# The first attention of a two-layer block: one folded value-output weight per head and five blocks of 128 keys

## What was changed

The value weights and the output weights of each head are multiplied once, before the first step, into a 128x128 matrix per head (`VW`), as was done for keys and queries. The values of a step are then eight products of the context with these, and their sum over heads and keys, weighted by the shares, is the attention's output: the outputs of single heads, their copy and the product with `Wout` go. The 8 x 77 keys are laid out as five blocks of 128 rows: four hold the first 64 keys of two heads each, the fifth the last 13 keys of all eight heads in slots of 16, padded with zeros. So GpSimd's multiplication by the reciprocal is in two parts and writes to another buffer (`PN0`), there are five transposes, and the output is one sum of five products. The value product is made as two products of 64 keys into the halves of one bank, and eight products of 32 columns of weights into four strips of rows in bank 6. The parts behind it move to one step earlier, and the order of the parts within a step is another one.

```diff
-    HD0 = H0 * DH0
+    BODY, SLOT = P // 2, P // H0
+    REST = J - BODY
+    ROWS0 = (H0 // 2 + 1) * P
+    assert 0 < REST <= SLOT and CW == BODY + 3 * SLOT
...
-    LAST_LAG_A, LAST_LAG_B, LAST_LAG_C = 7, 6, 17
+    LAST_LAG_A, LAST_LAG_B, LAST_LAG_C = 6, 6, 17
...
-    PICK_LAG = 11
+    PICK_LAG = 10
...
-    SCATTER_STEPS = 24
-    assert ROUTE0 <= COUNT_AT and SCATTER_AT < ROUTE0 + TURN and SCATTER_AT % 2 == 0
...
-                wait_free(sp, s["V0_mm"], 2 * k - 6)
+                wait_free(sp, s["V0_mm"], 4 * k - 12)
...
                 rooted(t)
                 if (b := t.at(3)) is not None:
+                    p = t.par(3)
+                    pv = P0[p].rearrange("q (h j) -> q h j", h=H0)
+                    share = rd0[p].rearrange("q (h o) -> q h o", o=1)
                     pool.wait_ge(s["rd0_made"], b + 1)
-                    pv = P0[t.par(3)].rearrange("q (h j) -> q h j", h=H0)
-                    g.tensor_tensor(pv, pv, rd0[t.par(3)].rearrange("q (h o) -> q h o", o=1).to_broadcast([P, H0, J]),
-                                    ALU.mult).then_inc(s["P0_made"], 1)
-                if (b := t.at(7)) is not None:
+                    wait_free(pool, s["PT0_mm"], 2 * (b - 1))
+                    g.tensor_tensor(PN0[p][:, 0:H0 * BODY].rearrange("q (h j) -> q h j", h=H0), pv[:, :, 0:BODY],
+                                    share.to_broadcast([P, H0, BODY]), ALU.mult).then_inc(s["P0_made"], 1)
+                    g.tensor_tensor(PN0[p][:, H0 * BODY:].rearrange("q (h j) -> q h j", h=H0)[:, :, 0:REST], pv[:, :, BODY:J],
+                                    share.to_broadcast([P, H0, REST]), ALU.mult).then_inc(s["P0_made"], 1)
+                if (b := t.at(6)) is not None:
                     pool.wait_ge(s["xn2_made"], b + 1)
-                    g.tensor_copy(XN[:, bass.ds(b, 1), :].rearrange("q o d -> q (o d)"), xn2[t.par(7)]).then_inc(s["XN_kept"], 1)
-
+                    g.tensor_copy(XN[:, bass.ds(b, 1), :].rearrange("q o d -> q (o d)"), xn2[t.par(6)]).then_inc(s["XN_kept"], 1)
+
+            pool.wait_ge(s["PN0_cleared"], 2)
...
-            for k in range(2):
+            for k in range(4):
+                folded = T0 if k < 2 else VW
                 act.wait_ge(s["t0_mm"], k + 1)
-                cp(T0[:, 4 * k:4 * k + 4, :].rearrange("p h d -> p (h d)"), PS[:, k, :], "t0_cp")
+                cp(folded[:, k % 2 * 4:k % 2 * 4 + 4, :].rearrange("p h d -> p (h d)"), PS[:, k, :], "t0_cp")
...
                     act.wait_ge(s["S0_sub"], b + 1)
-                    wait_free(act, s["PT0_mm"], 2 * (b - 1))
+                    wait_free(act, s["P0_made"], 2 * (b - 1))
                     A.activation(P0[t.par(3)], S0[t.par(3)], ACT.Exp, scale=DH0 ** -0.5).then_inc(s["exp0"], 1)
-                if (b := t.at(5)) is not None:
-                    act.wait_ge(s["OT0_mm"], b + 1)
-                    wait_free(act, s["Y0_mm"], b - 1)
-                    cp(OT0[t.par(5)], PS[:, 4, :], "OT0_cp")
-                if (b := t.at(1)) is not None:
-                    act.wait_ge(s["xT1_mm"], b + 1)
-                    wait_free(act, s["S0_mm"], b - 1)
-                    A.activation(xT1[t.par(1)], PS[:, 3, 0:D], ACT.Identity, bias=beta[:, 0:1],
-                                 scale=gamma[:, 0:1]).then_inc(s["xT1_cp"], 1)
-                if (b := t.at(7)) is not None:
-                    act.wait_ge(s["xT2_mm"], b + 1)
-                    wait_free(act, s["lg_mm"], b - 1)
-                    cp(xT2[t.par(7)], PS[:, 5, 0:D], "xT2_cp")
-                if (b := t.at(3)) is not None:
-                    p = t.par(3)
-                    act.wait_ge(s["V0_mm"], b + 1)
-                    wait_free(act, s["OT0_mm"], b - 1)
-                    cp(V0[p], PS[0:J, 2, :], "V0_cp")
                 if (b := t.at(0)) is not None:
 
                     half, width = t.ring(0, 2), H0 // 2 * 2 * J
                     act.wait_ge(s["KA_mm"], b + 1)
                     wait_free(act, s["S0_mm"], b - half - 2)
                     cp(KA[t.ring(0, 4) // 2][:, half * width:(half + 1) * width].rearrange("p (k w) -> p k w", k=2),
-                       PS[:, 6:8, 0:HB0 * J], "KA_cp")
+                       PS[:, 6:8, 0:SIDE], "KA_cp")
+                if (b := t.at(6)) is not None:
+                    act.wait_ge(s["xT2_mm"], b + 1)
+                if (b := t.at(1)) is not None:
+                    act.wait_ge(s["xT1_mm"], b + 1)
+                    wait_free(act, s["S0_mm"], b - 1)
+                    A.activation(xT1[t.par(1)], PS[:, 5, 3 * D:], ACT.Identity, bias=beta[:, 0:1],
+                                 scale=gamma[:, 0:1]).then_inc(s["xT1_cp"], 1)
+                if (b := t.at(6)) is not None:
+                    wait_free(act, s["lg_mm"], b - 1)
+                    cp(xT2[t.par(6)], PS[:, 5, 0:D], "xT2_cp")
+                if (b := t.at(3)) is not None:
+                    p = t.par(3)
+                    wait_free(act, s["Y0_mm"], b - 1)
+                    act.wait_ge(s["V0_mm"], 2 * b + 1)
+                    cp(V0[p][:, 0:H0 * BODY], PS[:, 2, :], "V0_cp")
+                    act.wait_ge(s["V0_mm"], 2 * b + 2)
+                    cp(V0[p][:, H0 * BODY:], PS[:, 6, SIDE:SIDE + P], "V0_cp")
                 if (b := t.at(4)) is not None:
-                    for q in range(2):
-                        act.wait_ge(s["PT0_mm"], 2 * b + q + 1)
-                        wait_free(act, s["OT0_mm"], b - 1)
-                        cp(PT0[t.par(4)][:, q * HB0 * P:(q + 1) * HB0 * P], PS[0:J, 2 + q, :], "PT0_cp")
+                    p = t.par(4)
+                    wait_free(act, s["Y0_mm"], b - 1)
+                    act.wait_ge(s["PT0_mm"], 2 * b + 1)
+                    cp(PT0[p][:, 0:H0 * BODY], PS[:, 3, :], "PT0_cp")
+                    act.wait_ge(s["PT0_mm"], 2 * b + 2)
+                    cp(PT0[p][:, H0 * BODY:], PS[:, 7, SIDE:SIDE + P], "PT0_cp")
...
-                if (b := t.at(7)) is not None:
-                    p = t.par(7)
-                    dve.wait_ge(s["rsa_made"], b + 7)
+                if (b := t.at(6)) is not None:
+                    p = t.par(1)
+                    dve.wait_ge(s["rsa_made"], b + 6)
                     wait_free(dve, s["xT2_mm"], b - 1)
                     wait_free(dve, s["XN_kept"], b - 1)
-                    normed_a(xn2[p], res(b), mva[p][:, 2:4], rsa[p][:, 1:2], "xn2_made")
-                if (b := t.at(6)) is not None:
-                    dve.wait_ge(s["Y0_mm"], b + 1)
-                    V.scalar_tensor_tensor(res(b), PS[:, 4, 0:D], tg[:, 0:1], res(b), ALU.mult,
-                                           ALU.add).then_inc(s["x1_made"], 1)
+                    normed_a(xn2[t.par(6)], res(b), mva[p][:, 2:4], rsa[p][:, 1:2], "xn2_made")
                 if (b := t.at(2)) is not None:
                     sv = PS[:, 0:2, 0:HB0 * J].rearrange("q k (h j) -> q k h j", j=J)
                     dve.wait_ge(s["S0_mm"], b + 1)
@@ -923,16 +933,20 @@
                     V.tensor_tensor(S0[t.par(2)].rearrange("q (k h j) -> q k h j", k=2, j=J), sv,
                                     mx0.rearrange("q (k h o) -> q k h o", k=2, o=1).to_broadcast([P, 2, HB0, J]),
                                     ALU.subtract).then_inc(s["S0_sub"], 1)
+                if (b := t.at(5)) is not None:
+                    dve.wait_ge(s["Y0_mm"], b + 1)
+                    V.scalar_tensor_tensor(res(b), PS[:, 4, 0:D], tg[:, 0:1], res(b), ALU.mult,
+                                           ALU.add).then_inc(s["x1_made"], 1)
                 if (b := t.at(0)) is not None:
                     dve.wait_ge(s["x_loaded"], b * 16 + 16)
                     gather_a(res(b), st1, "stats1", "agg1", b)
-                if (b := t.at(6)) is not None:
+                if (b := t.at(5)) is not None:
                     dve.wait_ge(s["x1_made"], b + 1)
...
-            pe.wait_ge(s["t0_cp"], 2)
+            for odd in range(2):
+                for k in range(H0 // 2):
+                    h = 2 * k + odd
+                    last = mm(PS[:, 2 + odd, k * D:(k + 1) * D], wvT[:, h * D:(h + 1) * D], woH[:, h * D:(h + 1) * D])
+                last.then_inc(s["t0_mm"], 1)
+            pe.wait_ge(s["t0_cp"], 4)
...
-                if (b := t.at(5)) is not None:
-                    p = t.par(5)
-                    pe.wait_ge(s["PT0_cp"], 2 * b + 2)
-                    wait_free(pe, s["x1_made"], b)
-                    for h in range(H0):
-                        rows = slice(h % 2 * DH0, (h % 2 + 1) * DH0)
-                        last = mm(PS[rows, 4, h // 2 * P:(h // 2 + 1) * P],
-                                  V0[p][:, h * DH0:(h + 1) * DH0], PT0[p][:, h * P:(h + 1) * P])
-                    last.then_inc(s["OT0_mm"], 1)
 
                 def keys_through(bank):
 
@@ -1355,66 +1365,75 @@
                                 pe.wait_ge(s["ctx_loaded"], b * 8 + 16)
                             wait_free(pe, s["KA_cp"], b)
```

(136 more changed lines are left out.)

2 lines of the change are left out of this document (1 added, 1 removed), and 2 rows, old and new, of the table _INS.

## The computation

```python
# x (64, 128, 128), media (64, 77, 128), Wq (128, 512), Wkv (128, 1024), Wout (512, 128), all float32
def _L0_xattn_ref(x, media, gamma, beta, Wq, Wkv, Wout):
    xn = _layernorm(x, gamma, beta)
    q = xn @ Wq
    kv = media @ Wkv
    k, v = jnp.split(kv, 2, axis=-1)
    # q, k and v are cut into 8 heads of 64; q is scaled by 64 ** -0.5
    sim = jnp.einsum('bhid,bhjd->bhij', q, k)
    attn = jax.nn.softmax(sim, axis=-1)
    out = jnp.einsum('bhij,bhjd->bhid', attn, v)
    out = out.transpose(0, 2, 1, 3).reshape(b, n, INNER)
    return out @ Wout

x = x + tanh(g_xattn[0]) * _L0_xattn_ref(_layernorm(x), ctx_1024, ...)
x = x + tanh(g_ffn[0]) * _L0_ffn_ref(_layernorm(x), ...)    # 16 experts, the best two of each token
x = x + tanh(g_xattn[1]) * _L1_xattn_ref(_layernorm(x), ctx_1024, ...)   # 16 heads of 8
x = x + tanh(g_ffn[1]) * _L1_ffn_ref(_layernorm(x), ...)    # one fp8 product
```

## The kernel as it stood

| what | us |
|---|---|
| median of 3 runs | 1138.06 |
| the profiled execution's own time | 1141.47 |
| its span in the trace | 1139.7 |
| TensorE, matmuls busy | 1021.4 |
| TensorE, weight loads busy | 844.8 |
| VectorE busy | 830.3 |
| ScalarE busy | 586.2 |
| GpSimd busy | 617.0 |

### Its profile

The page is one execution under the profiler, slowest core; times in us unless marked ns, Lnnn a source line. Parts: engine busy times, 40 slices in busy tenths (PEclk is TensorE's granted clock), DMA queues, the critical chain, the costliest instruction groups (busy, mean ns, idle before and its releaser), DMA issues. The chain is left out here.

```text
span 1139.7 us, 40047 instructions
## 1 busy us (share of the span) xinstructions
PE 1021.4 (90%) x13496; PEld 844.8 (74%) x13498; DVE 830.3 (73%) x2572; ACT 586.2 (51%) x1415; POOL 617.0 (54%) x963
## 2 busy tenths in 40 slices
PE   4999999999899998568889998699999999899993
PEld 4778787878677776457779887478888888788882
DVE  1777777777877765634445554589999999899984
ACT  1666666666455564223345443145555555556554
POOL 1333333333367677355542545558777777667656
PEclk9999999999899998789999999799999999999996
DMA  3412212333233310223334444211111111111101
GB/s 75 92 39 50 47 39 54 81 90 76 56 100 104 97 31 34 70 86 112 119 110 125 138 138 112 54 35 37 35 38 36 36 36 39 31 38 36 33 23 31
DMA packets 106903, 74.39 MB, mean 65 GB/s; under 512 B 21361, under 2 KB 98289, under 8 KB 106737
## 3 DMA queue, kind: packets, MB, share of 16 engines
q1 hardware_dynamic: 98544, 55.40, 18.8%
q0 software_dynamic: 8192, 16.79, 5.0%
HBM read 38.60 MB, written 33.55 MB: 63 GB/s over the span
## 5 line engine op out<-in xcount | busy, mean ns | idle before, releaser
L694 ACT ACTIVATE arena<-PS 77x512 f32<-77x512 f32 (+4 forms) x736 | 306.1, 441 | 402.1 <-PE PS L1306 257.4
L1306 PE MATMUL PS<-arena 128*32 128x128 f32 (+5 forms) x9488 | 432.9, 290 | 43.9 <-DVE arena L1275 19.3
L1306 PEld LDWEIGHTS PS<-arena 128*32 128x32 f32 (+4 forms) x9488 | 346.1, 145 | 111.2 <-DVE arena L1275 30.2
L1306 PE MATMUL PS<-w,arena 128*128 x960 | 199.6, 327 | 18.5 <-issue 12.2
L617 POOL DMA_INDIRECT moe_in<-moe_results,slot x128 | 129.1, 1008 | 158.2 <-PE PS L1306 77.1
L1306 PEld LDWEIGHTS PS<-w,arena 128*128 128x128 f32 x960 | 139.7, 201 | 39.9 <-issue 28.9
L531 POOL DMA_INDIRECT moe_rows<-moe_in,slot x128 | 126.0, 984 | 75.3 <-issue 36.6
L551 POOL TENSOR_TENSOR arena<-arena,minus_half 128x2 f32<-128x2 f32 (+1 forms) x70 | 47.9, 684 | 205.8 <-DVE arena L870 202.6
L1186 DVE TENSOR_TENSOR arena<-PS,b_rows 128x256 f32<-128x256 f32 x160 | 67.9, 424 | 85.0 <-PE PS L1306 60.6
L1306 PEld LDWEIGHTS PS<-arena,wk_wq 128*128 128x128 f32 x512 | 80.9, 199 | 45.7 <-issue 43.1
L759 ACT ACTIVATE arena<-PS 128x256 f32<-128x256 f32 x160 | 61.4, 384 | 100.7 <-PE PS L1449 80.1
(11 more groups left out here) (146 smaller groups left out, 1625.5 us busy)
## 6 DMA issues: line engine op xcount, KB each, us to landing
moe_rows<-zeros SPq DMA_DIRECT2D x64, 160.0 KB, 2.5
arena<-moe_rows SPq DMA_DIRECT2D x40, 256.0 KB
moe_results<-arena SPq DMA_DIRECT2D x40, 256.0 KB
residual<-in_x SPq DMA_DIRECT2D x64, 64.0 KB
w<-in_W SPq DMA_DIRECT2D x32, 128.0 KB
arena<-in_ctxC SPq DMA_DIRECT2D x64, 64.0 KB
out<-arena SPq DMA_DIRECT2D x64, 64.0 KB
arena<-in_ctxT SPq DMA_DIRECT2D x32, 77.0 KB
```

The source lines that it names most:

```text
L694: A.activation(o, i, ACT.Copy).then_inc(s[done], 1)
L1306: return T.matmul(o, l, r, start=start, stop=stop)
```

## Expected

TensorE was taken to set the first stage's pace: 41 us saved over 64 steps, about 3 for one step less, minus about 2 for the fold and 5 beside scatters, leaving about 37 to 40; predicted 1099 us, range 1086 to 1122.

## On the chip

Faster: a run takes 2.1% less time than it did.

The changed kernel takes 1116.24 us (median of 8 runs, 1112.12 to 1124.11), the kernel before 1140.96 us beside it (median of 8 runs, 1138.04 to 1142.63): a ratio of 0.979, 95% interval 0.976 to 0.983: faster by 24.7 us, clear of no change, while the interval leaves open whether it is more or less than 2%. Measured again later, it took 1113.99 us (median of 4) against 1137.5 us (median of 7), a ratio of 0.981 (0.976 to 0.986). The eight runs of the kernel after fall into two groups, four of 1118.8 to 1124.1 us and four of 1112.1 to 1113.7, all of them in the fast state, and what separates the groups is not known. The time lies inside the forecast range; the forecast gain was 39 us (1138.06 to 1099), and 24.7 us is 63% of it.

The account below looks back on a forecast made before the run.

Parts of the forecast that it names:

- 0.64 us a step: First stage, TensorE's step: summed terms -1.12 - 0.34 + 0.22 + 0.1 + 0.5, a gain of 41 us over 64 steps.
- outputs of the single heads vanish: First stage, group with the scores: of its 2.16 us a step, 1.12 are per-head outputs, which go.
- transposes, eight to five: First stage, TensorE's transposes: fewer of them, from 0.92 to 0.58 us a step.
- output product, 8 to 10 records: First stage, output product on TensorE: two more records, from 0.89 to 1.11 us a step.
- value product with the strips: First stage, value product: overlapping column halves add 0.1 us a step, 16 new strip records at 0.03 each add 0.5.
- Over 64 steps: First stage: the gain per step was taken to come in all 64 steps, 41 us together.
- There perhaps half of the gain is lost in some 24 steps.: First stage, steps where GpSimd also issues scatters: half the gain lost, 5 us.
- The second weight fold costs about 2: Multiplying value and output weights once before the first step: a cost of about 2 us.
- One step less gives about 3 us: First stage's pipeline, one step shorter: a gain of about 3 us.
- strips that don't overlap: Rival, value product: strips take 0.11 us each, net +0.6 us a step, kernel 1178 us; chance of slower 0.08.
- New waits inside the step: Doubt, first stage: strips waiting on the copy of the keys could eat part of the gain; no size or chance given.
- the 5.06 of the forecast: First stage, VectorE: its work of 5.06 us a step was said to fit into a step of 5.7.

## Looking back

### Why the prediction was right in direction and too high in size

**The main cause.** The kernel became faster, 1140.96 to 1116.24 us, because TensorE's stream in the first stage is 0.41 us a step shorter, 6.34 to 5.93 us, and TensorE sets that step. With VectorE's softmax sum cut to 16 of 77 keys, which took 13.6 us of busy time off VectorE in every 100, the step stayed at 5.926 us; with the strip products (the sixteen records with 32 columns of weights, for the last 13 keys of each head) left out it fell to 5.48. Over the 36 steady steps that is 14.6 us. The last 19 steps, with the scatters, gave another 14.6 us, 0.77 each. As bookkeeping, 7.8 of these are the same 0.41 us a step and 6.8 are what the scatters no longer cost; no run separates the two in the kernel after, and leaving out the strip products moved these steps by 0.14 us each only. About 1 us net comes from the shorter pipeline (4.5 won, 3.5 given back), against 3.5 us for the second fold at the start and 1.8 us in the first steps that a second profile of the same kernel did not show. That the time fell inside the forecast range of 1086 to 1122 us is in part luck, since two errors offset each other: the shorter stream gave about 22 us instead of 41, and the steps with the scatters gave 6.8 us more than that instead of losing 5.

**The term that was too large: 0.64 us a step.** The prediction took the work apart by the distances in one step and added up a gain of 0.64 us a step; it was 0.41. Term by term, what it said and what the timeline shows:

| term, us a step | predicted | measured |
|---|---|---|
| outputs of the single heads vanish (2.16 to 1.04 for the group with the scores) | -1.12 | -1.12 |
| transposes, eight to five | -0.34 | -0.33 |
| output product, 8 to 10 records | +0.22 | +0.22 |
| value product with the strips (0.86 to 1.59) | +0.60 | +0.73 |
| ahead of the values (0.11 to 0.20) | 0 | +0.09 |
| gating product behind them (0.14 to 0.24) | 0 | +0.10 |
| first keys of the step (0.63 to 0.53) | 0 | -0.10 |
| sum | -0.64 | -0.41 |

The terms on whole-array work were right to 0.01 us. All of the error lies at the products with partial weights. That they overlap was right: the body's four records of 512 columns take about 1.01 us in pairs, where two whole records took 0.86, and the sixteen strip records take 0.57 us with the change of shape behind them, 0.036 each (the forecast said 0.03). What was left out is that in these traces TensorE loses about 0.1 us each time the shape of its weights changes (0.202 us between starts ahead of the halves instead of 0.109, 0.529 ahead of the strips where 0.429 is usual, 0.223 from the last round of strips to the gating product instead of 0.109), and some more right behind it. The kernel before changed the shape twice a step (into the heads' outputs and out of them), the kernel after three times: whole to halves, halves to strips, strips to whole. The prediction saw neither the cost nor the count; it lay open in the kernel before, where the first group of keys took 0.63 us just behind the half-width products and the second, the same work elsewhere in the step, 0.52. Only one of the three changes was taken out, that from halves to strips: with the body of the values (their first 64 keys) made in four strips of 32 columns the step fell by 0.15 us to 5.77, and the kernel from 1113.99 to 1108.50 us. The prices of the other two are read from the distances and were not tried.

**"Over 64 steps".** The prediction multiplied by 64. The gain does not come in every step. The four distances with the routing of the first half were 8.0 us before and after: there TensorE waits for VectorE, and cutting VectorE's softmax sum to 16 of 77 keys, which did not move the steady step, took 0.5 us off each of them. So of the 63 distances 59 at most could carry the gain.

**"There perhaps half of the gain is lost in some 24 steps."** The forecast expected the steps in which GpSimd also scatters to lose half of their gain. This had the wrong sign. GpSimd was named as the doubt because it filled 66 us of 100 in the stretch from 300 to 400 us. It fills 79.67 now, and yet the last 19 distances fell by 0.77 us each, more than the 0.41 of the loop. The kernel before lost 0.53 us a step there, all of it to the scatters (6.87 us fell to 6.31 when they were moved behind the stage), and the kernel after only 0.17 (0.08 in a second profile). In the kernel before one place where it was lost can be seen, first ScalarE and then TensorE:

```profile
380.85 0.71 ACT L709 ACTIVATE arena<-arena 128x616 f32<-128x616 f32 x1
385.06 0.60 ACT L694 ACTIVATE arena<-PS 128x512 f32<-128x512 f32 x1 [3.49 <-remote]
```

```profile
383.90 0.69 PE L1306 MATMUL PS<-arena,wk_wq 128*128 128x154 f32 x4
385.71 1.16 PE L1306 MATMUL PS<-wo,arena 128*128 128x128 f32 x8 [1.12 <-ACT arena L694]
```

ScalarE stood idle for 3.49 us and copied the heads' outputs at 385.06 us, although their products were done by about 382.3; TensorE waited 1.12 us for that copy before the product with the output weights (385.71). Idle stretches of ScalarE that end like this one ("remote") come to 22.8 us in nine places between 300 and 455 us of the kernel before, to 5.7 us in four between 280 and 430 us of the kernel after, and there is none between 300 and 430 us with the scatters moved away. The change takes out this round trip within a step, from TensorE to ScalarE and back, and that fits the smaller loss; it was not tried by itself, and what keeps ScalarE idle while GpSimd scatters stays open.

**"The second weight fold costs about 2."** It cost 3.4. Timeline of TensorE at the start, kernel after:

```profile
12.53 3.78 PE L1320 MATMUL PS<-arena 64*128 64x128 f32 x16 [12.53 <-DMA logit_bias<-in_bias]
16.10 3.62 PE L1320 MATMUL PS<-moe_in 64*128 64x128 f32 x16
20.41 2.42 PE L1320 MATMUL PS<-arena,wk_wq 128*128 128x154 f32 x8 [0.69 <-ACT wv_wo L706]
```

The fold of values and outputs starts at 16.10 and the first key product, which waits for its copy, at 20.41; before, that product stood at 17.02. The forecast showed no row for its 2 us; sixteen records at the 0.11 us of the steady rows come to 1.8. Here they are 0.21 us apart, as at 445.5 us, inside a stretch (433 to 448 us) whose granted clock is 0.50, or 1.2 GHz. The windows view gives 1.00 for 12 to 20 us, but the trace holds no clock record before 36.1 us, and just there the distances between records halve. So the fold runs at the lower level, and a price from steady rows is half of the true one.

**"One step less gives about 3 us".** A pipeline with one step less was to save about 3 us. From the last reduction to the last logits 4.5 us were won, but 3.5 of them were given back behind. GpSimd's last scatter (start us, length us) and TensorE at the border of the stages, kernel after:

```profile
438.04 0.96 POOL L537 DMA_INDIRECT moe_rows<-moe_in,slot  x1 [0.30 <-issue]
```

```profile
432.20 0.61 PE L1320 MATMUL PS<-wg,arena 128*128 128x16 f32 x2 [0.37 <-ACT arena L706]
437.26 0.63 PE L1320 MATMUL PS<-arena,onesb 128*128 128x512 bf16 x1 [4.45 <-DVE arena L1015]
443.41 0.66 PE L1482 MATMUL PS<-ident,arena 128*128 128x128 f32 x2 [5.52 <-DMA arena<-moe_rows]
444.50 1.22 PE L1320 MATMUL PS<-w,arena 128*128 x2 [0.42 <-ACT arena L706]
```

The logits are done at 432.85 us, the last scatter is issued at 438.04, and the experts' first transposes wait 5.52 us for the load of the scattered rows. Before, the last scatter stood at 462.43 us and the last logits at 461.3, close together, and the wait that ended last was another:

```profile
468.42 0.66 PE L1463 MATMUL PS<-ident,arena 128*128 128x128 f32 x2 [2.23 <-DVE arena L1026]
```

There the first transposes followed VectorE's routing of the second half, behind the logits. The scatters came forward by 24.4 us, the logits by 28.5, and the experts by 25.0: in the kernel after it is the scatters that pass the gain on, and what the logits won beyond them is lost.

**Rival theories.** The strongest way to the other side, strips that don't overlap and cost 1.3 us more a step, did not happen. "New waits inside the step, the strips on the copy of the keys": the wait is there, as TensorE's weight loads in the kernel after show:

```profile
248.67 0.38 PEld L1320 LDWEIGHTS PS<-wv_wo,arena 128*32 128x32 f32 x16 [0.81 <-ACT arena L706]
```

But the copy ends at about 248.24 us, before the body of the values has gone through, and with the body made in strips of 32 columns, the wait where it was, the records followed each other at 0.429 us across it, with no gap. VectorE needed 5.55 us a step instead of the 5.06 of the forecast, and still fitted.

### What to carry to other kernels

Price products with partial weights by group, neighbours included, and count how often the shape of the weights changes in a step: here each change cost about 0.1 us and more (one of three tried, two read from distances), and giving neighbouring products one shape, even a smaller one with more instructions, won 0.15 us of 5.93. An engine that is 94% busy need not be the one that sets the pace: take work from it alone and see whether the step moves. A gain in a pipelined stage reaches the next stage only as far as the last producer across the border (here GpSimd's scatters) moves with it.

### What was not expected of the hardware

VectorE's two layer-norm operations became slower without any change to them. Groups of VectorE, 100 to 200 us, count, then busy us and mean ns; before, then after:

```profile
L874 DVE TENSOR_SCALAR arena<-residual,arena 128x128 f32 (+1 forms) x32 | 13.7, 465 | 0.9 <-issue 0.9
```

```profile
L888 DVE TENSOR_SCALAR arena<-residual,arena 128x128 f32 (+1 forms) x34 | 23.0, 716 | 0.9 <-issue 0.9
```

465 ns became 716 (522 with the softmax sum cut to 16 of 77 keys). In the kernel after they run at 250.06 to 251.34 us, alongside GpSimd's product with the shares at 249.88 to 250.93 and the one behind it; in the kernel before they began 0.8 us after GpSimd's product, and shared less of its time. That sharing is the cause is likely and was not tried by itself. It cost nothing, since VectorE had the room, but it is most of the way from 78% to 94% busy that the shorter step doesn't explain.

With the strip products out of TensorE's stream the next limit was not the 96% busy VectorE: the step was 5.483 us with and without VectorE's long sum. The timeline puts it on ScalarE, 61% busy, where three operations in a row stand ahead of the gating product; another order was not tried.
